# The third attention's relative products are made one pair further ahead, and the bias reload goes behind the next pair's store

### Which function is being tuned?

```python
def _L2_attn_ref(x, Wq, Wk, Wv, Wo, pek, pev):
    ...
    scores = jnp.einsum('bhqd,bhkd->bhqk', Q, K) / SCALE
    idx = _rel_idx(s)              # clip(k - q, -128, 128) + 128
    rel_k = pek[idx]
    scores = scores + jnp.einsum('bhqd,qkd->bhqk', Q, rel_k) / SCALE
    causal = jnp.tril(jnp.ones((s, s), dtype=bool))
    scores = jnp.where(causal[None, None], scores, -jnp.inf)
    attn = jax.nn.softmax(scores, axis=-1)
    out = jnp.einsum('bhqk,bhkd->bhqd', attn, V)
    rel_v = pev[idx]
    out = out + jnp.einsum('bhqk,qkd->bhqd', attn, rel_v)
    ...
```

### What does the change do?

Two constants of SyncE's and the other engines' schedule change. `AHEAD` goes from 8 to 12, so that MAKE goes from -17 to -21: products are made, copied and stored four steps (one pair) earlier against the scores. The reload of pair k stands at MAKE + 5 in place of MAKE + 4, which is the step of the store of pair k + 1, and behind it in the program. Against the scores, the store of a pair moves from t = 4k - 16 to 4k - 20, and the reload from 4k - 13 to 4k - 16. Slots, sizes and waits stay as they are.

```diff
 LEAD_R = 9
-AHEAD = 8
+AHEAD = 12
 PAIRS = 8 * B
...
                     sp.dma_start(diagonal(k % SLOTS_D), RS[:, k % 2]).then_inc(rel_stored[k % SLOTS_D], 16)
-                k = pair_of(t, MAKE + 4)
+                k = pair_of(t, MAKE + 5)
                 if k is not None:
                     sp.wait_ge(rel_stored[k % SLOTS_D], 16 * (k // SLOTS_D + 1))
```

### Where does the old version spend its time?

The page is one execution under the profiler, slowest core; times in us unless marked ns, Lnnn a source line. Parts: engine busy times, 40 slices in busy tenths (PEclk is TensorE's granted clock), DMA queues, the critical chain, the costliest instruction groups (busy, mean ns, idle before and its releaser), DMA issues. The chain is left out here.

```text
span 3685.6 us, 71011 instructions
## 1 busy us (share of the span) xinstructions
PE 2659.9 (72%) x26219; PEld 1502.9 (41%) x26283; DVE 2197.6 (60%) x4593; ACT 1588.7 (43%) x3977; POOL 858.7 (23%) x1125
## 2 busy tenths in 40 slices
PE   3788856676766787878787737877888417778886
PEld 2344434454543444444444324444444407712221
DVE  6676758455965666666666355554555433388885
ACT  3466622221224555555555324444444112266765
POOL 4000011221234444444444120000000050033220
PEclk8799978687878898989898867898889658889989
DMA  6322130001000000000000077787775362334331
GB/s 188 58 58 57 40 113 1 1 1 51 1 3 18 21 11 21 11 21 11 21 11 21 7 201 145 155 157 151 157 151 115 103 176 68 70 47 68 63 58 28
DMA packets 330547, 245.11 MB, mean 67 GB/s; under 512 B 56722, under 2 KB 305372, under 8 KB 330084
## 3 DMA queue, kind: packets, MB, share of 16 engines
q1 hardware_dynamic: 304836, 210.30, 26.9%
q0 software_dynamic: 9184, 21.03, 2.0%
q10 hardware_dynamic: 16192, 9.30, 0.9%
HBM read 125.70 MB, written 99.11 MB: 61 GB/s over the span
## 5 line engine op out<-in xcount | busy, mean ns | idle before, releaser
L859 DVE TENSOR_REDUCE a_soft_NM<-a_soft_s_ps 128x2 f32<-128x1024 f32 (+3 forms) x512 | 512.5, 1019 | 164.6 <-PE a_soft_s_ps L785 95.3
L905 ACT ACTIVATE a_soft_PTS<-a_soft_st_ps 128x512 f32<-128x512 f32 (+3 forms) x1024 | 457.6, 522 | 141.7 <-PE a_soft_st_ps L761 94.8
L1234 ACT ACTIVATE a_soft_PTS<-a_soft_st_ps 128x512 f32<-128x512 f32 (+3 forms) x512 | 196.2, 438 | 285.0 <-PE a_soft_st_ps L1116 284.6
L756 PE MATMUL a_soft_st_ps<-a_soft_QS,a_soft_KS 50*128 50x512 bf16 (+4 forms) x1024 | 257.2, 363 | 47.3 <-ACT a_soft_PTS L905 26.6
L798 PE MATMUL a_soft_o_ps<-a_soft_PTS,a_soft_VR 128*32 128x512 f32 (+3 forms) x2048 | 245.1, 552 | 0.1
L2519 POOL TENSOR_TENSOR f_run_QK<-f_run_QK,w_RAW 128x512 f32<-128x512 f32 x128 | 163.1, 1275 | 350.7 <-DVE w_RAW L2574 348.4
L2388 PE MATMUL f_run_ps<-f_WQKV,f_run_HT 128*128 128x512 f32 x384 | 229.2, 688 | 18.8 <-POOL f_run_HT L2512 10.6
L2712 ACT ACTIVATE f_run_PB<-f_run_ps,f_run_MX 128x128 f32<-128x128 f32 x512 | 180.3, 378 | 135.0 <-DVE f_run_MX L2596 135.0
L2365 PE MATMUL f_run_ps<-net_ident,f_run_PB 128*128 128x128 f32 x512 | 87.2, 327 | 154.8 <-DVE f_run_PB L2584 154.8
L2596 DVE TENSOR_REDUCE f_run_MX<-f_run_ps 128x8 f32<-128x1024 f32 x64 | 78.4, 1225 | 187.8 <-PE f_run_ps L2355 187.8
L1191 DVE TENSOR_REDUCE a_soft_FAR<-a_soft_s_ps 128x1 f32<-128x128 f32 (+1 forms) x256 | 79.7, 353 | 176.4 <-PE a_soft_s_ps L1094 176.1
(11 more groups left out here) (421 smaller groups left out, 6395.8 us busy)
## 6 DMA issues: line engine op xcount, KB each, us to landing
a_BIAS<-skew_d SPq DMA_DIRECT2D x128, 382.0 KB, 5.7
skew_d<-net_XNT SPq DMA_DIRECT2D x64, 512.0 KB, 7.9
query_rows_d<-a_proj_PARTS SPq DMA_DIRECT2D x96, 128.0 KB, 3.2
key_rows_d<-a_proj_PARTS SPq DMA_DIRECT2D x96, 128.0 KB, 3.4
a_soft_QS<-query_rows_d SPq DMA_DIRECT2D x32, 384.0 KB
f_run_V<-f_run_V SPq DMA_DIRECT2D x16, 512.0 KB, 4.5
heads_d<-a_soft_OS SPq DMA_DIRECT2D x384, 18.0 KB
query_rows_d<-a_proj_PARTS POOLq DMA_DIRECT2D x48, 128.0 KB, 3.3
```

Source lines behind the costliest of these rows:

```text
L756: last = pe.matmul(st_ps[:, e % 3, q0:S], cols(KS, KX, buf, par, g, kb * P, P), cols(QS, KX, buf, par, g, q0, S - q0), start=True, stop=fu ...
L859: dve.tensor_reduce(NM[:, T % 2, j, p, :], s_ps[:, ring["s", a] % 2, :, 0:width(j)], AX.X, ALU.max, negate=True).then_inc(max_ready, 1)
L905: act.activation(PTS[:, T % 2, 2 * p + par, kb, q0:S], st_ps[:, e % 3, q0:S], ACT.Exp, scale=scale).then_inc(probs_ready, 1)
L1234: act.activation(probs(T, 2 * p + par, kb, kb * P, S - kb * P), st_ps[:, e % 3, kb * P:S], ACT.Exp).then_inc(probs_ready, 1)
```

### How long did it take before?

| what | value |
|---|---|
| median of 3 runs | 3711.63 us (3709.48 to 3713.55) |
| profiled execution, its own time | 3687.38 us |
| span of its trace | 3685.6 us |
| mean granted TensorE clock, whole span | 0.851 |
| third attention, 2210 to 2840 us: PE, DVE, ACT busy | 510.60, 329.35, 289.66 us of 630 |
| the same stretch: DMA share, moved | 0.76, 151 GB/s |
| stores of products (`skew_d`) | 512.0 KB each, 7.9 us from issue to landing |
| reloads of the bias (`a_BIAS`) | 382.0 KB each, two a pair, 5.7 us to landing |

### What happened to the run time?

Run time went down by 1.4%.

| | before | after |
|---|---|---|
| median | 3710.56 us of 4 runs | 3658.88 us of 4 runs (3658.16 to 3661.33) |
| ratio | 1 | 0.9863 (0.9846 to 0.988) |
| profiled execution, its own time | 3687.38 us | 3659.25 us |
| span of its trace | 3685.6 us | 3657.5 us |

The kernel became faster by 51.7 us; 3655 had been predicted. The two traces differ by only 28.1 us, because the profiled execution of the kernel before was 23 us under the median of its timed runs. How much the change is worth differs from chip to chip, as the experiments show.

What follows compares the result with a forecast made beforehand. The prediction took SyncE's program to set the third attention's pace, with TensorE bounding it otherwise. It credited 62 of 73.7 us of TensorE's waits, less about 6 us at the start: net 56 us, so 3655 us, range 3618 to 3692.

Steps and rivals of the forecast that it cites:

- SyncE as the pace-setter: Third attention: SyncE's program sets the pace, waiting 4.9 us for the store in each of 64 pairs, 313.8 us in all.
- What frees SyncE: SyncE's queue: products made four steps sooner make the store one pair old at its reload, so SyncE need not stand still.
- The credit for TensorE's waits: Third attention: 62 us credited of TensorE's 73.7 us of waits, 65.3 for the maxima and 8.4 for VectorE at the scores.
- The feared outcome: Maxima behind a whole store and reload land too late: 1.2 us more in 64 pairs, 77 us, so 3790 us; slower 0.07.
- The start: Ahead of the first scores: one more pair of products, and a second store before the first reload, cost about 6 us.
- The rest: Third attention: TensorE's 37.7 us of waits for ScalarE's copies stay; DMA engines, 76% busy, have room for a shorter period.

### Why was the prediction right on the time, and where its steps missed?

**The cause.** What made the kernel faster is the new place of the reload in SyncE's program, behind the next pair's store. With the reload moved alone, and the products made no earlier, SyncE's waits between a store and its reload fell from 305.0 to 13.9 us on one chip, and the kernel won 24.1 us there. On a second chip the same edit won 32.6 of the 46.1 us that the whole change won beside it (3717.2 us before, 3684.6 with the order alone, 3671.2 with both). Before, SyncE sent a store and the small maxima, stood still until the store had landed, sent the reload, and only then could send anything more. That loop set the pace: in the traces of the two kernels the median distance from one pair to the next fell from 9.96 to 8.43 us, and 38 of 63 distances were under 9 us in place of 14 (by the starts of the matmuls that turn the maxima).

**SyncE as the pace-setter: right.** The prediction said that SyncE's program sets the pace, and read it from 4.9 us of waiting for a store in every pair. Sending the small transfers of the maxima from GpSimd's queue instead, with the rest as before, agreed with it: the time stayed (ratio 0.9997, 0.9981 to 1.0013), SyncE's waits for the store grew to 432.1 us, and TensorE waited for VectorE in place of part of its waits for the maxima (41.0 us of these were left, 59.0 before on that chip). The part of TensorE's waits for the maxima that went was thus a sign of the slow loop and no cost of its own; for the rest this is not shown, as the small transfer took 5.7 us (median) to land from that queue too. The Trainium skill's page DMA: Bandwidth & Descriptors, section Issuing engines are not separate DMA queues, states that transfers begun by different engines run on the same 16 DMA engines and interleave; by that rule a second issuing engine adds no bandwidth. The unchanged time agrees, though with 4 KB a pair the run was no test of bandwidth.

**What frees SyncE: wrong.** The prediction said that making the products four steps sooner makes the store one pair old when the reload comes up. The products made sooner alone left 301.5 us of the wait and took 4.3 us more (ratio 1.0012). Making them sooner moves the store and the reload alike, so the reload stays three steps behind its own store, and in most pairs only the small maxima go between them. The order does the work: it puts the next pair's store, and with it a whole pair's time, between the two.

**What the sooner products are for: not foreseen.** With only its place in the program changed, the reload comes so late against the scores that VectorE waits 122.5 us for the bias, in 49 places over 64 pairs. Making the products one pair further ahead brings this to 1.3 us and is worth 13.5 us on the same chip (3684.6 to 3671.2), but only once the order has freed SyncE.

**The credit for TensorE's waits: too large.** The prediction took 62 us off the 73.7 us that TensorE waits for the maxima and for VectorE. In the traces the waits for the maxima fell by 34.2 us (65.3 to 31.1) and those for VectorE at the scores by 1.7 (8.4 to 6.7), 35.9 together; of the 8.4 only 0.4 lay in the stretch from the first to the last turned scores. And not all of that arrived: TensorE's idle time in this stretch fell by only 15.5 us, because gaps for which the profile shows no releaser ("issue") grew from 13.4 to 32.2 us; what they wait for stays open. What remains of the waits for the maxima is mostly what the prediction named, the loads of a new batch of queries and keys, but they cost more than was left for them: 11.7 us were held back, and 31.1 us stayed. TensorE's timeline after has five of the six remaining waits here, each 17.7 to 19.3 us behind a batch load (SyncE issues these at 2373.44, 2450.23, 2529.33, 2609.22 and 2689.69 us):

```profile
2391.88 0.61 PE L1116 MATMUL a_soft_st_ps<-a_QS,a_KS 50*128 50x512 bf16 x2 [4.51 <-DMA a_QS<-a_soft_MT]
2467.89 0.61 PE L1116 MATMUL a_soft_st_ps<-a_QS,a_KS 50*128 50x512 bf16 x2 [5.08 <-DMA a_QS<-a_soft_MT]
2547.66 0.61 PE L1116 MATMUL a_soft_st_ps<-a_QS,a_KS 50*128 50x512 bf16 x2 [5.59 <-DMA a_QS<-a_soft_MT]
2627.36 0.61 PE L1116 MATMUL a_soft_st_ps<-a_QS,a_KS 50*128 50x512 bf16 x2 [6.32 <-DMA a_QS<-a_soft_MT]
2708.97 0.61 PE L1116 MATMUL a_soft_st_ps<-a_QS,a_KS 50*128 50x512 bf16 x2 [6.81 <-DMA a_QS<-a_soft_MT]
```

**The feared outcome: it came in five of 64 pairs.** The prediction named what would make the kernel slower: maxima that now go behind a whole store and a whole reload, and land too late. In most pairs they do not, since both are sent before the maxima are copied (a store at 2436.26, the reload at 2436.74, the maxima at 2440.38 us). Behind these five batch loads they do. SyncE takes 7.3 to 8.7 us there to issue the two transfers of one reload, in place of 1.3 to 2.5 away from batch loads, and the maxima, whose place is behind it, leave 4.7 to 6.0 us after ScalarE has copied them. In the first of the five the copy ended at 2379.98 us:

```profile
2377.22 7.77 SPq L1038 DMA_DIRECT2D a_BIAS<-skew_d  x2
2385.04 1.33 SPq L1044 DMA_DIRECT2D a_QS<-a_soft_MT  x2
```

These five are 28.3 of the 31.1 us that are left of TensorE's waits for the maxima. In the kernel before, it was the issue of the maxima themselves that took 2.7 to 5.7 us behind a batch load. Why an issue takes so long there is not shown.

**TensorE's clock: left out of the sum.** Half of what the stretch lost is busy time, 15.3 of 30.8 us, and 16.2 of 32.7 us on the chip where both kernels were traced. The matmuls are nearly the same (8578 before, 8569 after). The granted clock of the stretch rose from 0.87 to 0.90 in the traces of the two kernels, and from 0.89 to 0.93 on that chip. Behind the 4.51 us wait above, the granted clock was 0.50 from 2391.9 to 2397.0 us, after 1.00 ahead of the wait. The same two matmuls of 512 columns take 0.61 us behind each of the long waits above, and 0.39 us in 49 of the 64 pairs, the clock's two levels of 1.2 and 2.4 GHz. The Trainium skill's page TensorE: Matmul & The Clock Gate, section What's actually happening, states that the throttled clock is the default and that activity releases it; these rows agree. In the stretch before, the clock fell 25 times and TensorE had 33 gaps of over 1 us; after, it fell 15 times, with 18 such gaps. In these two traces fewer gaps and a higher clock go together; that the one brought the other is argued and not shown. With the products made sooner alone the clock rose too, to 0.89 from 0.87 for the kernel before on the same chip, though there were 34 such gaps in place of 33. That was no gain: busy time was 516.5 us in place of 527.0, yet the time did not fall, which fits SyncE's loop with its 301.5 us of waiting still setting the pace. The clock also differs between executions of one kernel: the kernel before had 0.87 in two traces and 0.89 in a third.

**The start: wrong in size.** The prediction charged 6 us for making one more pair of products ahead of the first scores. From the first store to the first turned scores the kernel before took 33.5 us and the kernel after 32.5, so nothing was lost; making the products sooner without the new order did cost 8.7 us there.

**The rest: right.** TensorE's waits for ScalarE's copies of the products stayed as the prediction said, 38.1 us before and 40.7 after, and the DMA engines had room: their share of the stretch went from 0.74 to 0.80.

**Why the sum came out near.** 56 us were predicted and 51.7 measured, but that is in good part luck. Of the 62 us credited to TensorE's waits, the two traces show 15.5 us of idle time, and 15.3 us of busy time that the sum did not have; the remaining 21 us of the 51.7 lie in no trace. The gain also depends on the chip: the same two kernels differ by 46 us on one chip and by 32 on another. Where both were traced on one chip, the stretch fell by 32.7 us and the medians by 32.0. The larger gains go with a slower kernel before (3717 and 3711 us against 3688); why it was slower stays open, since no execution of it at those times was traced.

### What carries over to other kernels?

Where one engine issues a transfer out and the transfer back that depends on it, put other work of its program between the two, at least the next transfer out: with the order alone, some 290 us of waiting left that engine's program (305.0 to 13.9). Then check what the later reload does to its reader, and make its source earlier by as much. Check too what now stands behind the reload: here the maxima left 4.7 to 6.0 us late behind five of the batch loads. A wait of the bottleneck engine for a small transfer can be only the sign of a slow issuing loop; moving that transfer to another queue, and looking at how fast it lands there, helps to tell.

### What was not expected of the hardware?

- The same kernel had medians of 3694, 3717 and 3688 us on three chips, a spread of 0.8%, more than the 13.5 us that the sooner products are worth; only kernels timed on the same chip could be told apart here.
- Single traces scatter too: the order alone took 604.6 us for the stretch on one chip and 620.2 on another, so a part worth 13.5 us could be told only from the times of two kernels on the same chip.
- About half of the shorter stretch is busy time of TensorE at a higher clock and not shorter waits: 0.87 to 0.90 granted, 15.3 us of busy time less for nearly the same matmuls.
- In the kernel after, issuing the two transfers of one reload took SyncE 6.7 to 8.7 us behind each of the six batch loads, and 1.3 to 2.5 us elsewhere.
